# Experts in three half-precision products, both weight sets split on the chip, with the zero rows and the first attention stacks loaded elsewhere

**Profiler page.** The page is one execution under the profiler, slowest core; times in us unless marked ns, Lnnn a source line. Parts: engine busy times, 40 slices in busy tenths (PEclk is TensorE's granted clock), DMA queues, the critical chain, the costliest instruction groups (busy, mean ns, idle before and its releaser), DMA issues.

```text
span 667.3 us, 15503 instructions
## 1 busy us (share of the span) xinstructions
PE 602.3 (90%) x4350; PEld 381.7 (57%) x4351; DVE 490.2 (73%) x1209; ACT 385.0 (58%) x785; POOL 380.4 (57%) x699
## 2 busy tenths in 40 slices
PE   3899996879999999969999999999999999999962
PEld 2685442769888888734446555455454454555431
DVE  5746644237788888798787887898888978988525
ACT  2674333322333333329787796886977969869841
POOL 5440775158888888833334464655654645546572
PEclk9999999789999999969999999999999999999977
DMA  8899999665222222102112323233132232330212
GB/s 258 293 302 300 297 336 365 132 112 154 64 63 71 70 64 63 49 32 66 41 49 76 94 72 97 71 99 97 38 115 83 72 95 76 100 97 10 91 42 89
DMA packets 61658, 78.34 MB, mean 117 GB/s; under 512 B 8850, under 2 KB 49714, under 8 KB 61618
## 3 DMA queue, kind: packets, MB, share of 16 engines
q1 hardware_dynamic: 58354, 68.92, 34.4%
q0 software_dynamic: 3264, 8.94, 4.1%
HBM read 44.59 MB, written 31.36 MB: 114 GB/s over the span
## 4 chain that ended last, share of the span: by engine, by line
PE 47%; POOL 19%; issue 12%; DVE 9%; DMA 6%; ACT 3%; SPq 2%; POOLq 1%; DVEq 1%; ACTq 0%
PE psum L1019 11%; PE psum L1004 9%; PE psum L984 8%; PE psum L1062 5%; POOL sorted_x L408 5%; POOL factor L673 4%; POOL ends L683 3%; PE psum L325 3%; PE psum L985 3%; DVE mx L1164 3%; POOL factor L677 3%; DMA XN<-in_x 2%; PE psum L1044 2%; ACT region L1108 2%; PE psum L1033 2%
## 5 line engine op out<-in xcount | busy, mean ns | idle before, releaser
L1108 ACT ACTIVATE region<-psum,scales 128x512 f32<-128x512 f32 (+1 forms) x384 | 220.7, 616 | 66.5 <-PE psum L1004 63.4
L1164 DVE TENSOR_REDUCE mx<-psum 128x1 f32<-128x512 f32 (+3 forms) x512 | 223.2, 482 | 44.9 <-PE psum L985 40.2
L1267 POOL TENSOR_SCALAR_AFFINE_SELECT region<-region 128x384 f32<-128x384 f32 x128 | 68.3, 533 | 158.8 <-ACT region L1108 158.4
L984 PE MATMUL psum<-work 96*128 96x512 f16 (+3 forms) x512 | 142.9, 307 | 6.4 <-DVE mx L1164 5.9
L1004 PE MATMUL psum<-work 98*128 98x512 f16 (+3 forms) x512 | 132.3, 301 | 0.0
L1019 PE MATMUL psum<-region,v_aug 128*32 128x512 f32 (+3 forms) x1024 | 96.2, 449 | 10.7 <-issue 4.5
L985 PE MATMUL psum<-mask_b,ident_b 128*128 128x128 bf16 x512 | 100.7, 223 | 0.0
L1004 PEld LDWEIGHTS psum<-work 98*128 98x128 f16 x512 | 44.6, 97 | 67.7 <-ACT region L1108 57.5
L726 PE MATMUL psum<-region,ends 128*128 x312 | 74.5, 382 | 0.6 <-issue 0.3
L755 ACT ACTIVATE ends<-ends 128x256 f32<-128x256 f32 x39 | 16.3, 417 | 99.4 <-POOL ends L685 99.4
L984 PEld LDWEIGHTS psum<-work 96*128 96x128 f16 x512 | 50.5, 99 | 31.9 <-DVE mx L1164 13.5
(11 more groups left out here) (142 smaller groups left out, 999.4 us busy)
## 6 DMA issues: line engine op xcount, KB each, us to landing
region<-in_w SPq DMA_DIRECT2D x16, 512.0 KB, 7.5
split_qk<-work SPq DMA_DIRECT2D x32, 256.0 KB, 8.8
work<-split_qk SPq DMA_DIRECT2D x128, 64.0 KB, 2.3
sorted_x<-ends SPq DMA_DIRECT2D x10, 514.0 KB, 6.8
sorted_g<-ends SPq DMA_DIRECT2D x39, 128.0 KB, 1.7
ends<-sorted_x SPq DMA_DIRECT2D x35, 128.5 KB, 2.1
v_all<-work SPq DMA_DIRECT2D x8, 512.0 KB, 6.2
work<-split_qk SPq DMA_DIRECT2D x32, 128.0 KB, 2.4
```

The lines of the kernel that those rows point to most:

```text
L984: t_.matmul(psum[:, bank, col:col + n], q_stack[0:M_ROW, h, i * P:n], k_stack[0:M_ROW, h, 0:n], start=True, stop=False)
L1108: a.activation(probs[:, slot, c * T:c * T + n], psum[:, EXP_BANK + c, 0:n], ACT.Exp, scale=scales[:, 2:3]).then_inc(exp_done, 1)
L1164: last = v.tensor_reduce(mx[:, i, h:h + 1], psum[:, MAX_BANK + c, col:col + (i + 1) * P], axis=AX_X, op=ALU.max)
L1267: g_.affine_select(out=three, in_=three, compare_op=ALU.is_ge, fill=0.0, base=0, pattern=[[0, 3], [1, P]], channel_multiplier=-1)
```

**Timings so far.**

- time, median of 3 (lowest, highest): 665.56 us (665.4, 665.82)
- profiled execution: its time, its span: 669.07 us, 667.3 us
- mean granted TensorE clock: 0.969
- TensorE busy, share of the span: 602.3 us, 90%
- VectorE: 490.2 us, 73%
- ScalarE: 385.0 us, 58%
- GpSimd: 380.4 us, 57%
- DMA, mean rate over the span: 117 GB/s, 78.34 MB

**Task.**

```python
# x: 8 x 512 x 256; 16 heads of 16; 8 experts, w1 8 x 256 x 512, w2 8 x 512 x 256
xn = layernorm(x)
# attention: causal softmax over 512, then the projection and a LayerNorm
q, k, v = split(xn @ w_qkv)
attn = softmax(mask(q @ k.T / sqrt(16)))
s = layernorm(attn @ v @ w_proj + b_proj + xn) * g1 + be1
# experts: each token goes to the one expert whose gate is highest
probs = softmax(xn @ gate_w.T); top = max(probs); e = argmax(probs)
y = gelu(xn @ w1[e], exact) @ w2[e] * (top / (top + 1e-8))
g = silu(layernorm(y) * g2 + be2)
out = x + s * g
```

**Change tried.** The experts' two products are no longer taken in float32 but as three half-precision products (high by high, high by low, low by high). Both weight sets are scaled by powers of two found on the chip from the sums of their squares (ScalarE squares them, TensorE sums over partitions, VectorE makes the exponents) and are then split, high half by ScalarE and low half by VectorE. The halves of expert e take the place of the area before it. All of w1 is loaded ahead of the token turns, and each part of w2 ahead of the stores of its batch. Activations and hidden layer are split for each tile. The transposed tokens are kept elsewhere, the zero rows come from a smaller tile read four times, the filler rows of the attention stacks are loaded over six steps, and the first stacks in the last steps of the experts. The copies of an expert's w1 and of the output rows to other buffers are gone. GpSimd's factor takes three steps instead of four.

```diff
-        region = sb("region", [P, 2 * E * KC * HID])
-        w1_sb = region[:, 0:E * KC * HID].rearrange("p (e k h) -> p e k h", e=E, k=KC)
-        w2_sb = region[:, E * KC * HID:2 * E * KC * HID].rearrange("p (e c d) -> p e c d", e=E, c=HC)
+        region = sb("region", [P, 2 * (E + 1) * KC * HID])
+        w1_area, w2_area = (region[:, a * (E + 1) * KC * HID:(a + 1) * (E + 1) * KC * HID] for a in range(2))
+        kept_last = sb("kept_last", [P, 2, TT * D])
+        factors = sb("factors", [P, 5])
...
+    w1_plain, w2_plain = (area.rearrange("p (e n) -> p e n", e=E + 1)[:, 1:] for area in (w1_area, w2_area))
+    w1_split, w2_split = (area.rearrange("p (e n) -> p e n", e=E + 1)[:, 0:E].bitcast(F16).rearrange("p e (a n) -> p e a n", a=2)
+                          for area in (w1_area, w2_area))
...
-    zero = ends[:, 4 * W:4 * W + TT * (D + 1)]
-
-    xT_kept = w2_sb.rearrange("p e c d -> p e (c d)").rearrange("p b (k n) -> p b k n", k=KC)
+    zero = env["v_next"].rearrange("p t d -> p (t d)")[:, 0:D + 1]
+    zero_tiles = zero.rearrange("p (o d) -> p o d", o=1).broadcast_to([P, TT, D + 1])
+    xT_kept = [ends[:, n * W:(n + 1) * W].rearrange("p (k n) -> p k n", k=KC) for n in range(6)]
+    xT_kept += [kept_last[:, n].rearrange("p (k n) -> p k n", k=KC) for n in range(2)]
...
+        for n in range(E):
+            sp.dma_start(w1_plain[:, n].rearrange("p (k h) -> p k h", k=KC), w1_parts[:, n]).then_inc(w1_loaded, 16)
         sp.wait_ge(zero_made, 1)
...
-                sp.dma_start(zero_rows[n], zero).then_inc(zero_stored, 16)
-                sp.dma_start(w1_sb[:, bass.ds(n, 1)], w1_parts[:, bass.ds(n, 1)]).then_inc(w1_loaded, 16)
+                sp.dma_start(zero_rows[n], zero_tiles).then_inc(zero_stored, 16)
...
-                    a.activation(xT_kept[:, bass.ds(n, 1), k, :], psum[:, 2 * s + k, :].rearrange("p (o n) -> p o n", o=1), ACT.Copy).then_inc(xt_kept, 1)
+                    a.activation(xT_kept[n][:, k, :], psum[:, 2 * s + k, :], ACT.Copy).then_inc(xt_kept, 1)
+            if i > 0:
+                act.wait_ge(w1_loaded, 16 * E)
+                for e in range(3 * (i - 1), min(3 * i, E)):
+                    at_least(act, w1_squared, e)
+                    a.activation(w1_split[:, 0, 0, :], w1_plain[:, e], ACT.Square, accum_out=sums[:, 0, e:e + 1]).then_inc(w1_squared, 1)
...
+            sp.dma_start(w2_plain[:, n].rearrange("p (c d) -> p c d", c=HC), w2_parts[:, n]).then_inc(w2_loaded[n], 16)
             for part in range(PARTS):
                 sp.wait_ge(lo_done, PARTS * n + part + 1)
                 sp.dma_start(split_qk[n, part], halves[:, s, part]).then_inc(split_stored[s][part], 16)
-            sp.dma_start(w2_sb[:, bass.ds(n, 1)], env["w2"].rearrange("e (c p) d -> p e c d", p=P)[:, bass.ds(n, 1)]).then_inc(w2_loaded, 16)
...
+        pe.wait_ge(w1_squared, E)
+        t_.matmul(psum[:, COUNT_BANKS[0], NT * E:NT * E + E], ones[:], sums[:, 0], start=True, stop=True)
...
+        pe.wait_ge(w2_squared, E)
+        pe.wait_ge(lo_done, PARTS * (B - 1))
+        t_.matmul(psum[:, SUM_BANK, 0:E], ones[:], sums[:, 0], start=True, stop=True).then_inc(w2_summed, 1)
...
+        def square_w2(e):
+            act.wait_ge(w2_loaded[e], 16)
+            act.wait_ge(w1_summed, 1)
+            at_least(act, w2_squared, e)
+            a.activation(w2_split[:, 0, 0, :], w2_plain[:, e], ACT.Square, accum_out=sums[:, 0, e:e + 1]).then_inc(w2_squared, 1)
+
+        def split_w1(e):
+            act.wait_ge(w1_scaled, 1)
+            at_least(act, w1_lo, e)
+            a.activation(w1_split[:, e, 0, :], w1_plain[:, e], ACT.Copy, scale=factors[:, 0:1]).then_inc(w1_hi, 1)
...
+                if i > 0:
+                    n = 2 * (i - 1) + s
+                    square_w2(n)
+                    split_w1(n)
+                    if n == B - 3:
+                        square_w2(n + 1)
+                        square_w2(n + 2)
+                        split_w1(n + 1)
+                        split_w1(n + 2)
 
         turns(act, turn)
+        act.wait_ge(w2_scaled, 1)
+        for e in range(E):
+            at_least(act, w2_lo, e)
+            a.activation(w2_split[:, e, 0, :], w2_plain[:, e], ACT.Copy, scale=factors[:, 2:3]).then_inc(w2_hi, 1)
...
+        scale_chain = Chain(dve, scale_sem)
+
+        def exponent(n):
+
+            scale_chain(v.tensor_scalar(expo[:, n:n + 1], total_i[:, n:n + 1], 23, None, ALU.arith_shift_right))
+            scale_chain(v.tensor_scalar(expo2[:, n:n + 1], expo[:, n:n + 1], 1, None, ALU.add))
+            scale_chain(v.tensor_scalar(expo[:, n:n + 1], expo2[:, n:n + 1], 1, None, ALU.arith_shift_right))
+
+        def power(n, exponents, slope, offset):
+
+            scale_chain(v.tensor_scalar(bits[:, 0:1], exponents, float(slope), float(offset), ALU.mult, ALU.add))
+            scale_chain(v.tensor_scalar(bits[:, 1:2], bits[:, 0:1], 1.0, None, ALU.max))
+            scale_chain(v.tensor_scalar(factors[:, n:n + 1].bitcast(I32), bits[:, 1:2], 23, None, ALU.logical_shift_left))
+
+        dve.wait_ge(w1_summed, 1)
+        exponent(0)
+        power(0, expo[:, 0:1], -1, 205)
+        power(1, expo[:, 0:1], 1, 49)
+        power(3, expo[:, 0:1], -1, 201)
+        dve.sem_inc(w1_scaled, 1)
+
+        def split_w1(e):
+            dve.wait_ge(w1_hi, e + 1)
+            v.scalar_tensor_tensor(out=w1_split[:, e, 1, :], in0=w1_plain[:, e], scalar=factors[:, 0:1], in1=w1_split[:, e, 0, :],
+                                   op0=ALU.mult, op1=ALU.subtract).then_inc(w1_lo, 1)
...
+                if i > 0:
+                    n = 2 * (i - 1) + s
+                    split_w1(n)
+                    if n == B - 3:
+                        split_w1(n + 1)
+                        split_w1(n + 2)
 
         turns(dve, turn)
+        dve.wait_ge(w2_summed, 1)
+        scale_chain(v.tensor_reduce(total[:, 1:2], psum[:, SUM_BANK, 0:E], axis=AX_X, op=ALU.add))
+        exponent(1)
+        power(2, expo[:, 1:2], -1, 205)
+        scale_chain(v.tensor_tensor(expo2[:, 0:1], expo[:, 0:1], expo[:, 1:2], ALU.add))
+        power(4, expo2[:, 0:1], 1, -25)
+        dve.sem_inc(w2_scaled, 1)
+        for e in range(E):
+            dve.wait_ge(w2_hi, e + 1)
+            v.scalar_tensor_tensor(out=w2_split[:, e, 1, :], in0=w2_plain[:, e], scalar=factors[:, 2:3], in1=w2_split[:, e, 0, :],
+                                   op0=ALU.mult, op1=ALU.subtract).then_inc(w2_lo, 1)
...
-                env["load_unit"](sp)
-            if known is not None and known - 3 in range(env["NG"]):
-                env["load_stack"](sp, 0, known - 3)
-            if known == 7:
+            if known is not None and known - 2 in range(6):
+                env["load_unit"](sp, known - 2)
+            if known is not None and known - STACK_STEP in range(env["NG"]):
+                env["load_stack"](sp, 0, known - STACK_STEP)
+            if known == STACK_STEP + env["NG"]:
...
-                g_.tensor_scalar(r, y_mv[:, u.s % 2, 1:2], top, top, ALU.mult, ALU.mult).then_inc(factor_steps, 1)
+                wait(tops_read, u.n + 1)
+                g_.tensor_scalar(r, y_mv[:, u.s % 2, 1:2], tops_2[:, u.s:u.s + 1], EPS, ALU.mult, ALU.add).then_inc(factor_steps, 1)
                 wait(factor_steps, FACTOR_STEPS * u.n + 1)
-                g_.tensor_scalar(r, r, EPS, None, ALU.add).then_inc(factor_steps, 1)
+                g_.tensor_tensor(r, r, minus_half[:, 0:1], ALU.pow).then_inc(factor_steps, 1)
...
-                pe.wait_ge(xst_done, u.n + 1)
-                pe.wait_ge(w1_placed, u.n + 1)
+                e = expert(u)
+                pe.wait_ge(xst_lo, u.n + 1)
                 at_least(pe, gelu_done, u.n - 1)
+                if known == 0:
+                    pe.wait_ge(w1_lo, E)
                 for c in range(HC):
+                    n = 0
                     for k in range(KC):
-                        last = t_.matmul(psum[:, H_BANK + u.s % 2, c * P:(c + 1) * P], w1_now[u.s % 2][:, k, c * P:(c + 1) * P],
-                                         xsT[:, u.s % 2, k, :], start=(k == 0), stop=(k == KC - 1))
+                        for w, x in TERMS:
+                            last = t_.matmul(psum[:, H_BANK + u.s % 2, c * P:(c + 1) * P],
+                                             w1_split[:, bass.ds(e, 1), w, k, c * P:(c + 1) * P].rearrange("p o n -> p (o n)"),
+                                             xsT[:, u.s % 2, x, k, :], start=(n == 0), stop=(n == 3 * KC - 1))
+                            n += 1
                 last.then_inc(h_ready, 1)
...
-                pe.wait_ge(gelu_done, u.n + 1)
-                at_least(pe, y_done, u.n - 1)
+                pe.wait_ge(hid_lo, u.n + 1)
+                at_least(pe, normed, u.n - RING + 1)
                 if known == 1:
                     pe.wait_ge(lo_done, PARTS * B)
-                    pe.wait_ge(env["w2_loaded"], 16 * E)
+                    pe.wait_ge(w2_lo, E)
+                n = 0
                 for c in range(HC):
```

(92 more changed lines are left out.)

45 lines of the change are left out of this document (29 added, 16 removed).

**Estimate beforehand.** The expert stage was taken to move the end, its tiles bound by VectorE's ring, with attention unchanged. 665.6 + 3 (later start) + 9 (slower tiles) = 678 us, likeliest 677, 8 in 10 between 661 and 690.

**Effect.** Run time went up by 12.9%.

The changed kernel takes 751.3 us, median of 4 (750.46 to 753.89), against 665.48 us for the kernel before in the same comparison: ratio 1.1287, 95% interval 1.1252 to 1.1321. It is 86 us slower. The profiled execution took 752.11 us, with a span of 750.4 us and a mean granted clock of 0.941.

What follows compares the result with a forecast made beforehand.

Steps and rivals of the forecast that it cites:

- 9 us for slower tiles: Expert stage, steady tiles: 0.25 us more than the earlier 3.89 us over some 36 tiles, +9 us.
- 3 us for a later start of the experts: Before the first tiles: third second-layer product near 150 us instead of 147.4, the removed stall more than paid back, +3 us.
- VectorE's ring: Each expert tile: VectorE makes the low half last, behind the previous tile's statistics, which wait for its product; 4.1 to 4.3 us.
- TensorE's work falls: Second-layer product per tile: twelve half-precision passes instead of eight records of 1.89 us, estimated at 1.4 us.
- 8 us for the token turns: Turn 1: ScalarE waits for all of w1, near 35 us, then eight squares; projections end 8 us later, near 120 us.
- A tail of 20 us: Projections to first second-layer product: last squares, sum, twelve small VectorE steps, eight w2 splits of about 1.2 us; about 20 us.
- 9 us back from the stall of the filler rows: Start of the experts: filler rows held everything until 141.8 us before; the change removes this stall of 9 us.
- The way to faster: Expert stage: shorter ring, GpSimd freed of steps sets 3.5 us tiles, 14 us less, near 655 us; faster at 0.18.

**Why the prediction was wrong.**

The prediction was 677 us, between 661 and 690, and slower at 0.77. The direction was right; 12 us were forecast and 86 came. It had two terms: 9 us for slower tiles, where 41 us came, and 3 us for a later start of the experts, where 45 us came.

The main cause, 45 of the 86 us, was not among its terms: TensorE's own instruction queue. Both expert products now take their weights at addresses that depend on the tile's expert. With the weights at fixed addresses and all else as changed, the kernel took 706.18 us instead of 751.3, and the 38 intervals between the 39 tiles 154.0 us instead of 195.3 (kernel before: 154.2). In the changed kernel the queue reads the list of experts twice per tile (297 to 303 ns each as a rule, with 151 ns and more of register work behind each) and makes 24 address steps of 46 ns, where it made one read and 4 steps before. Using the same weights for every tile is not what helped: with every tile sent to expert 0 and the reads and steps kept, the steady tile stayed at 5.05 us (steady means the average of four intervals in a row behind the first ten). How the 45 us divide between reads and address steps was not run. As the traces read, the longer float32 products had left enough queued work to hide the queue's work (TensorE was busy 98.9 of the 101 us from 150 to 251), and the short half-precision products do not.

The other 41 us come from the later start of the experts, mostly from the token turns and from the splitting of w2 into halves (below).

Point by point:

- **The steady tile at 4.1 to 4.3 us by VectorE's ring (product, statistics, bias, normalise, gate, low half, next product), 9 us in all.** This step named the wrong limit. The steady tile was 5.05 us. The ring is real and was sized well: with fixed addresses the steady tile is 4.12 to 4.21 us, and the product starts 0.06 us after the low half. But with the low half made ahead of the statistics, which opens the ring, and the addresses kept, the kernel took 750.99 us: no change. This is the step that failed most: the prediction costed engines by their instructions' durations and never costed the instructions that the profile does not count as busy. As a second limit the ring costs what was forecast or less: the steady tile is 4.18 us on average with fixed addresses and was 3.98 in the kernel before, 0.20 us more where 0.25 were taken.
- **TensorE's work falls, the second layer to 1.4 us.** It took 1.50 us. For the hidden layer no fall came: 24 records in 2.13 us, where 16 float32 records took 1.97. With fixed addresses it is 1.50 us.
- **3 us for the start of the experts, made up of the next three points.** The comparison behind it was misread. The prediction put the first second-layer product near 142 us and the third near 150, and took the product at 147.4 us before as the third. It was the fifth; the first started at 126.3 us:

```profile
L726 PE MATMUL psum<-region,ends x40: 379/379/634, 126.3 to 149.1; 128*128 x40
```

(40 records up to 150 us, 8 to a product: five products.) From 142 us on, at some 4 us a tile, the fifth would have stood near 158 us, so the prediction's own steps give about 11 us and not 3. Measured, the first started at 171.2 us and the fifth at 191.7, 44.6 us after its time in the kernel before.

- **8 us for the token turns.** They lost 18.0 us. The wait for all of w1 and the squares in ScalarE's queue were foreseen. What was missed: the store of v, which frees the buffer that ScalarE fills next, queued behind w1 and took 13.7 us, and in turns 2 and 3 the squares stand ahead of ScalarE's copies, so TensorE waits. With each of its three pauses (7.46, 3.13 and 1.96 us) the granted clock was 0.50, that is 1.2 GHz, for 3.4 to 6.8 us, and the 16 products behind the pause took 5.48 to 6.07 us, where 16 others of the same turn took 3.73 to 3.83. With w1's loads back between the turns and the squares left out, the turns ended at 53.7 us and the kernel took 734.0 us. The Trainium skill (DMA: Bandwidth & Descriptors, section "Two DMAs through the same engine are not ordered") says that descriptors within one queue of one DMA engine start in order; the late store agrees with it.
- **A tail of 20 us from the projections to the second layer.** It was 40.8 us, from 130.4 to 171.2. The eight splits of w2 were taken at 1.2 us each, as if ScalarE and VectorE overlapped. But the halves of one expert lie in the area of the expert before, so each high half waits for the low half before it: 2.50 us a pair, 20 us in all. With one split instead of eight the first statistics came 18.6 us earlier and the kernel took 736.17 us. Further, the last part of w2 landed only 4.7 us after the last projection, and the first products then ran at half clock (granted 0.50 between 150 and 167 us, that is 1.2 GHz, after TensorE had been busy 1.26 us in 16), 2.74 us for a hidden layer that later took 2.13.
- **9 us back from the stall of the filler rows.** Little came back: two intervals of 8.73 and 7.04 us remain while these rows are loaded, against one of 9.07 before. Into each of the two fell a read of the list that took 1.94 us instead of 0.30; behind the first TensorE stood idle for 2.45 us, and then the second layer took 2.74 us instead of 1.50 (the granted clock was 0.50 from 204.1 to 207.5 us). With fixed addresses the same rows are loaded and no interval is over 4.21 us. So with the rows loaded over six steps their stall was gone, and, as the traces read, the queue's slow reads brought most of it back.
- **The way to faster, tiles of 3.5 us set by GpSimd.** It never came into reach: even with the addresses fixed and the ring open the steady tile is 3.97 us.

As ratios to the kernel before, the change stands at 1.129. Taking back the addresses gives 1.061, the token turns 1.098, seven of the splits 1.102 (the last from a single execution). The three savings add up to about 0.125 of the 0.129. They were not run together, and the two at the start each lost 2.7 to 2.8 us again in the tiles, so that they add up is likely and not shown.

**What to carry to other kernels.**

Cost the instruction queue of an engine like the engine itself. When a float32 product is cut into several short half-precision ones with addresses from registers, count the reads and address steps per product, and ask what queued work hides them; fixed addresses, or a copy to a fixed place by another engine as the old kernel made, may be worth more than the products save. Where a split in place writes its result over its neighbour's source, two engines no longer overlap: count the sum of their steps, not the longer one. And a load moved to the front of a queue delays each store behind it.

**What the runs showed of the hardware.**

- A read of one value from SBUF into a register of TensorE's queue took 297 to 303 ns (shortest and median). While DMAs wrote the filler rows, four single reads took 1.27 to 1.94 us; in the kernel before the longest, 1.89 us, also came in that stretch. That these writes are the reason was seen only by time, and not tried.
- The same 24 half-precision products of 128 columns took 2.13 us with 16 address steps between them (0.083 us from start to start) and 1.50 us with none (0.056 us), both at full granted clock. The float32 version had taken 1.97 us in 16 records.
- Tiles need not be even: with fixed addresses and the low half first they took 5.15 and 2.79 us by turns, and in the changed kernel four in a row took 5.66, 4.69, 4.81 and 5.02 us, so only a mean over such a group (3.97 and 5.05 us) can be compared.
